# Two feed-forward blocks at the start of a token-mixing kernel: all of k first, z copied out by VectorE, other bank and DMA order

**Profile.** The page is one execution under the profiler, slowest core; times in us unless marked ns, Lnnn a source line. Parts: engine busy times, 40 slices in busy tenths (PEclk is TensorE's granted clock), DMA queues, the critical chain, the costliest instruction groups (busy, mean ns, idle before and its releaser), DMA issues.

```text
span 1247.0 us, 18080 instructions; the slowest of 8 cores (1239.5 to 1247.0 us)
## 1 busy us (share of the span) xinstructions
PE 1155.6 (93%) x5232; PEld 513.6 (41%) x5232; DVE 943.1 (76%) x1508; ACT 645.9 (52%) x960; POOL 336.0 (27%) x476
## 2 busy tenths in 40 slices
PE   2899998999989999899998999899998999989998
PEld 1344443444434444344443444344443444434443
DVE  3576798986756889898657688979765877989943
ACT  5756544573655455446535635446553555445621
POOL 5512352611111252431121116162001103526100
PEclk9899998999999999899998999989999999989999
DMA  9995010115331010103351101011434100101111
GB/s 172 191 167 82 9 27 1 34 43 152 102 76 35 0 35 1 26 18 97 98 152 27 26 1 34 1 34 33 122 100 119 26 10 9 27 1 35 38 64 68
DMA packets 106511, 71.54 MB, mean 57 GB/s; under 512 B 90928, under 2 KB 91056, under 8 KB 106416
## 3 DMA queue, kind: packets, MB, share of 16 engines
q1 hardware_dynamic: 98352, 55.71, 17.4%
q0 software_dynamic: 8064, 14.68, 7.8%
HBM read 46.26 MB, written 16.78 MB: 51 GB/s over the span
## 4 chain that ended last, share of the span: by engine, by line
PE 58%; DVE 17%; issue 9%; DMA 8%; ACT 4%; POOL 3%; DVEq 1%; SPq 0%; ACTq 0%; POOLq 0%
PE G L309 29%; PE G L322 14%; PE G L324 14%; DVE X L439 5%; DMA R<-x 3%; DMA fwvt_s<-fwvt 3%; ACT X L645 3%; DVE S L536 3%; DMA out<-R 2%; DVE G L542 2%; DVE S L496 1%; DVE small L427 1%; DVE small L428 1%; DVE R L549 1%; PE D L373 1%
## 5 line engine op out<-in xcount | busy, mean ns | idle before, releaser
L439 DVE SCALAR_TENSOR_TENSOR X<-zfm,small,X 128x512 bf16<-128x512 bf16 x448 | 317.4, 744 | 47.2 <-ACT X L645 47.2
L645 ACT ACTIVATE X<-zfm,sml_s 128x512 bf16<-128x512 bf16 x448 | 286.2, 709 | 15.5 <-PE G L309 15.5
L309 PE MATMUL G<-X,fwkt_s 128*128 128x512 bf16 x1024 | 229.3, 382 | 4.9 <-DVE X L439 4.3
L322 PE MATMUL G<-fwvt_s,E 128*128 128x512 bf16 x512 | 198.0, 387 | 13.9 <-DVE E L453 12.7
L595 ACT ACTIVATE ztm<-R,small 128x1024 bf16<-128x1024 f32 x96 | 118.5, 1236 | 154.7 <-POOL small L784 154.5
L322 PE MATMUL G<-fwrt_s,X 128*128 128x512 bf16 x512 | 195.0, 381 | 3.8 <-ACT E L677 3.4
L778 POOL TENSOR_SCALAR small<-small 128x1 f32<-128x1 f32 x96 | 24.8, 259 | 643.3 <-DVE small L430 642.9
L324 PE MATMUL G<-fwvt_s,E 128*128 128x512 bf16 x512 | 197.7, 386 | 0.0
L324 PE MATMUL G<-fwrt_s,X 128*128 128x512 bf16 x512 | 195.1, 381 | 0.0
L309 PE MATMUL G<-X,wrt_s 128*128 128x512 bf16 x512 | 133.6, 395 | 23.8 <-DVE X L439 23.8
L309 PEld LDWEIGHTS G<-X,fwkt_s 128*128 128x128 bf16 x1024 | 100.4, 98 | 129.8 <-issue 13.5
(11 more groups left out here) (59 smaller groups left out, 1233.5 us busy)
## 6 DMA issues: line engine op xcount, KB each, us to landing
R<-x SPq DMA_DIRECT2D x32, 512.0 KB, 3.9
out<-R SPq DMA_DIRECT2D x32, 512.0 KB, 2.8
fwkt_s<-fwkt POOLq DMA_DIRECT2D x8, 256.0 KB, 11.1
fwrt_s<-fwrt POOLq DMA_DIRECT2D x8, 256.0 KB, 21.2
fwvt_s<-fwvt POOLq DMA_DIRECT2D x8, 256.0 KB, 30.8
wkt_s<-wkt POOLq DMA_DIRECT2D x8, 256.0 KB, 18.2
wvt_s<-wvt POOLq DMA_DIRECT2D x8, 256.0 KB, 26.5
wrt_s<-wrt POOLq DMA_DIRECT2D x8, 256.0 KB, 34.9
```

The source lines that it names most:

```text
L309: last = t_.matmul(bank(f), w3[name][:, j, 128 * cc:128 * (cc + 1)], x[:, cc, :], start=cc == 0, stop=cc == 7)
L322: t_.matmul(bank(f), a, w3[name][:, cc, 0:512], start=cc == 0, stop=cc == 7)
L439: v.scalar_tensor_tensor(x, z3[seq_of(p)][:, cc, LEAD - 1:LEAD + BLK - 1], omu_ap(p, m, cc), x, ALU.mult, ALU.add).then_inc(vX, 1)
L645: s_.activation(xslot(p, m)[:, cc, :], z3[seq_of(p)][:, cc, LEAD:LEAD + BLK], AF.Identity, scale=mu_ap(p, m, cc)).then_inc(aM, 1)
```

**Old kernel.**

| what | value |
|---|---|
| median of 3 executions | 1250.06 us (lowest 1249.43) |
| profiled execution: time, span of the slowest core | 1248.53 us, 1247.0 us |
| spans of the 8 cores | 1239.5 to 1247.0 us |
| granted TensorE clock, mean | 0.977 to 0.982 |
| busy over the span | PE 93%, DVE 76%, ACT 52%, POOL 27% |
| chain of waits, by engine | PE 58%, DVE 17%, issue 9%, DMA 8%, ACT 4%, POOL 3% |

**Reference program.**

```python
x = x + 0.5 * ffn(layernorm(x))      # x: 16 x 2048 x 1024, f32
x = x + attn(layernorm(x))
x = x + 0.5 * ffn(layernorm(x))

def ffn(x):                          # same weights both times
    x_prev = shift_by_one_token(x)
    xr = mu_r * x + (1 - mu_r) * x_prev
    xk = mu_k * x + (1 - mu_k) * x_prev
    return sigmoid(xr @ W_r) * (square(relu(xk @ W_k)) @ W_v)
```

**Patch.** It acts on phases 0 and 1 and on the entry of phase 2.

- TensorE: k of phase 0, then k of phase 1, then r and v of phase 0, then r and v of phase 1. In each of the two k stages the first four chunks are computed together in four banks, channel chunk by channel chunk, as the mixes come; the last four one after the other. The transposes of phase 1 stand between the later chunks of phase 0.
- The transposed tiles go in turns to `Tp` and to the bank `D`. For phases 0 and 1 VectorE copies them out instead of ScalarE; for phase 2 it is ScalarE as before.
- The tokens of sequence 1 are asked for after chunk 1 of `fwkt` instead of chunk 5; GpSimd computes the norm factors between parts of `fwkt`.
- `ka` of phase 1 and one tile of tanh lie in the room of `wot`, whose load now waits for the last v tile of phase 1.
- The second mix of phase 2 has its last four chunks in the k stage of phase 2 (`late_mixes`).

```diff
+        def first_k_stage(p):
+            f0 = k_fill(p)
+            x = xslot(p, 0)
+            for j in range(4):
+                bank_free(f0 + j)
+                weight_ready(p, "fwkt", j)
+            for cc in range(8):
+                t_.wait_ge(vX, 8 * mix_no(p) + cc + 1)
+                for j in range(4):
+                    mm = t_.matmul(bank(f0 + j),
+                                   w3["fwkt"][:, j, 128 * cc:128 * (cc + 1)],
+                                   x[:, cc, :], start=cc == 0, stop=cc == 7)
+                    if cc == 7:
+                        mm.then_inc(sK, 1)
+            for j in range(4, 8):
+                if p == 0 and j == 4:
+                    transposes(1, 0)
+                    transposes(1, 1)
+                elif p == 0 and j < 7:
+                    transposes(1, j - 3)
+                chunk(p, 0, "fwkt", j, f0 + j).then_inc(sK, 1)
...
         for t in range(4):
             transposes(0, t)
-        for p in range(NPH):
+        first_k_stage(0)
+        first_k_stage(1)
+        ffn_rest(0)
+        ffn_rest(1)
+        for p in range(2, NPH):
...
+    def tbuf(n):
+        return D[:].bitcast(BF16) if n % 2 else Tp[:]
...
 # VectorE
+        def first_two():
+            for t in range(4):
+                stats(0, t)
+            for t in range(4):
+                evict_z(0, t)
+            for cc in range(8):
+                mix(0, 0, cc)
+            for t in range(4):
+                stats(1, t)
+            for t in range(4):
+                evict_z(1, t)
+            for cc in range(8):
+                mix(1, 0, cc)
+            for cc in range(8):
+                mix(0, 1, cc)
+            for j in range(8):
+                square(0, j)
+            for j in range(8):
+                square(1, j)
+                mix(1, 1, j)
+            for t in range(4):
+                gated_tile(0, t)
+                residual(0, t)
+                stats(2, t)
...
-            return p > 0 and is_attn(p - 1)
+            return p == 2 or p > 2 and is_attn(p - 1)
...
 # GpSimd
-        weight("fwkt", 0, 8)
+        weight("fwkt", 0, 2)
         g.wait_ge(sC, 16 * 3)
-        for t in range(4):
+        rstd(0, 0)
+        weight("fwkt", 2, 4)
+        for t in range(1, 4):
             rstd(0, t)
+        weight("fwkt", 4, 8)
         weight("fwrt", 0, 8)
-        weight("fwvt", 0, 8)
         for t in range(4):
             rstd(1, t)
+        weight("fwvt", 0, 8)
...
                 g.wait_ge(sT, 4 * PET)
+                g.wait_ge(sV, 8)
                 weight("wot", 0, 8)
...
 # SyncE
-                y.wait_ge(sW["fwkt"][5], 16)
+                y.wait_ge(sW["fwkt"][1], 16)
```

More of the change, by code:

```diff
@@ L82, with rv_order, k_fill, rv_fill @@
 VR = vr_fill()
+RV0 = ["r0", "r1", "r2", "v0", "r3", "v1", "v2", "v3"]
+RV = ["r0", "v0", "r1", "v1", "r2", "v2", "r3", "v3"]
+def rv_order(p):
+    return RV0 if p == 0 else RV
+def k_fill(p):
+    return 8 * p if p < 2 else fill_no(p)
+def rv_fill(p):
+    return 16 + 16 * p if p < 2 else fill_no(p) + 8
 def from_load(p):
@@ L133, in _build_nc @@
     idb = w_sb["wot"][:, 0:128]
+    ka_1 = w_sb["wot"][:, 128:128 + 8 * BLK]
+    th_2 = w_sb["wot"][:, 5120:5120 + 2 * C].bitcast(F32)
     G = [ps(f"G{k}", [128, 2 * BLK], F32) for k in range(RING // 2)]
@@ L154, in gj, with ka, th_place, th @@
         return Eb[:, 2 * BLK * j:2 * BLK * j + BLK]
[L156 to L161, removed]
+    def ka(p, j):
+        return (ka_1 if p == 1 else Eb)[:, BLK * j:BLK * (j + 1)]
+    def th_place(p, t):
+        return (0, 1, 2, 0)[t] if p == 0 else t % 2
+    def th(p, t):
+        k = th_place(p, t)
+        return th_2 if k == 2 else E[:, 4 * BLK + C * k:4 * BLK + C * (k + 1)]
+    def tbuf(n):
+        return D[:].bitcast(BF16) if n % 2 else Tp[:]
     def bank(f):
@@ L186, in rden_of, with rv_bank @@
         return X[slot_no(p, 0)][:].bitcast(F32)[:, 3 * BLK:4 * BLK]
+    def rv_bank(p, name):
+        return rv_fill(p) + 2 * rv_order(p).index(name)
     def vbank(p, j):
-        return bank(fill_no(p) + 8 + VR.index(f"v{j}"))
+        return bank(rv_fill(p) + VR.index(f"v{j}"))
     def rbank(p, j):
-        return bank(fill_no(p) + 8 + VR.index(f"r{j}"))
+        return bank(rv_fill(p) + VR.index(f"r{j}"))
     sW = {n: [sem(f"w_{n}{k}") for k in range(8)] for n in WNAMES}
@@ L217, in _build_nc @@
     aN = sem("z_normed")
-    aEv = sem("z_evicted")
+    aEv = sem("z_evicted_by_act")
     aZ = sem("z_before")
@@ L226, in _build_nc @@
     vS = sem("mean_var")
+    vEz = sem("z_evicted_by_dve")
     vX = sem("mixed")
@@ L240, in emptied, with of_k, of_rest @@
     def emptied():
-        out = []
-        for p in range(NPH):
+        def of_k(p):
+            return [(aK, 8 * p + j + 1) for j in range(8)]
+        def of_rest(p):
             fi, ai = ffn_no(p), attn_no(p)
-            out += [(aK, 8 * p + j + 1) for j in range(8)]
+            out = []
             if is_attn(p):
@@ L252, in emptied @@
             else:
-                for t in range(4):
-                    out += [(aTf, 4 * fi + t + 1)] * 2
-                    out += [(vU, 4 * fi + t + 1)] * 2
+                for name in rv_order(p):
+                    t = int(name[1])
+                    out += [(aTf if name[0] == "r" else vU,
+                             4 * fi + t + 1)] * 2
+            return out
+        out = of_k(0) + of_k(1) + of_rest(0) + of_rest(1)
+        for p in range(2, NPH):
+            out += of_k(p) + of_rest(p)
         return out
@@ L281, in bank_free, with tile_evicted @@
                 t_.wait_ge(*EMPTIED[f - RING])
+        def tile_evicted(n):
+            if n < 8:
+                t_.wait_ge(vEz, n + 1)
+            else:
+                t_.wait_ge(aEv, n - 7)
         def transposes(p, t):
@@ L285, in transposes @@
             t_.wait_ge(aN, n + 1)
-            if n > 0:
-                t_.wait_ge(aEv, n)
+            if n >= 2:
+                tile_evicted(n - 2)
             z = ztm[n % 2]
@@ L290, in transposes @@
             for cc in range(8):
-                last = t_.transpose(Tp[:, cc * 128:(cc + 1) * 128],
+                last = t_.transpose(tbuf(n)[:, cc * 128:(cc + 1) * 128],
                                     z[:, cc * 128:(cc + 1) * 128], idb)
@@ L328, in k_stage @@
         def k_stage(p, name):
-            f0 = fill_no(p)
+            f0 = k_fill(p)
             for j in range(8):
                 chunk(p, 0, name, j, f0 + j).then_inc(sK, 1)
[L332 to L337, removed]
+        def first_k_stage(p):
+            f0 = k_fill(p)
+            x = xslot(p, 0)
[17 more added lines that the diff above has]
+                chunk(p, 0, "fwkt", j, f0 + j).then_inc(sK, 1)
@@ L338, in ffn, with ffn_rest @@
+        def ffn_rest(p):
+            fi = ffn_no(p)
             t_.wait_ge(vX, 8 * (mix_no(p) + 2))
             x = xslot(p, 1)
-            for t in range(4):
+            for name in rv_order(p):
+                t = int(name[1])
                 c = slice(128 * t, 128 * (t + 1))
[L342 to L350, removed]
+                f = rv_bank(p, name)
+                if name[0] == "r":
+                    token_tile(p, t, f, lambda cc: x[:, cc, c],
+                               "fwrt").then_inc(sR, 1)
+                    if p == 1 and t == 0:
+                        transposes(2, 0)
+                        transposes(2, 1)
+                else:
+                    if t == 0:
+                        t_.wait_ge(vKa, 8 * fi + 8)
+                    token_tile(p, t, f, lambda cc: ka(p, cc)[:, c],
+                               "fwvt").then_inc(sV, 1)
+                    if p == 1 and t == 0:
+                        transposes(2, 2)
+                        transposes(2, 3)
@@ L352, in attn @@
         def attn(p):
-            f0, ai = fill_no(p) + 8, attn_no(p)
+            f0, ai = rv_fill(p), attn_no(p)
             def o_pair(f, t, cc):
@@ L402, in tensor_program @@
             else:
-                ffn(p)
+                k_stage(p, "fwkt")
+                ffn_rest(p)
     def vector_program(v):
@@ L442, in mix, with evict_z @@
                                    ALU.add).then_inc(vX, 1)
-        def late_mixes(p):
-            return p > 0 and is_attn(p - 1)
+        def evict_z(p, t):
+            n = 4 * p + t
+            v.wait_ge(sT, n + 1)
+            v.tensor_copy(z3[seq_of(p)][:, :,
+                                        LEAD + 128 * t:LEAD + 128 * (t + 1)],
+                          tbuf(n).rearrange("p (cc t) -> p cc t",
+                                            cc=8)).then_inc(vEz, 1)
+        def late_mixes(p):
+            return p == 2 or p > 2 and is_attn(p - 1)
@@ new lines, in square, with gated_tile, residual @@
+        def square(p, j):
+            v.wait_ge(aK, 8 * p + j + 1)
+            v.tensor_mul(ka(p, j), ka(p, j), ka(p, j)).then_inc(vKa, 1)
+        def gated_tile(p, t):
+            fi = ffn_no(p)
+            v.wait_ge(sV, 4 * fi + t + 1)
```

(126 more changed lines are left out.)

1 line of the change is left out of this document (removed).

**Forecast.** TensorE was taken to bound the kernel, with only its first 127 us changed. Phase 2 would begin 7.5 to 8 us sooner, less up to 1 us for late mixes: 1250 - 8 + 1 = 1243; predicted 1242 us, range 1236 to 1248.

**After the run.** Run time went up by 1.6%.

| | before | with the change |
|---|---|---|
| median, all executions | 1250.46 us | 1276.08 us |
| lowest | 1249.43 us | 1269.14 us |
| ratio, 95% interval | 1 | 1.0156 (1.0127 to 1.0186) |
| spans of the 8 cores | 1239.5 to 1247.0 us | 1256.5 to 1267.6 us |
| mean granted clock | 0.977 to 0.982 | 0.965 to 0.974 |

The median of 1276.08 us, like some of the later ones, has disturbed executions in it, which the ratios leave out. By the ratio the kernel is 1.6 per cent slower, some 19.5 us, where 8 us less was forecast.

The account below looks back on a forecast made before the run.

Parts of the forecast that it names:

- 2 to 3 us of waiting for sequence 1's first mixes: Between k's start and phase 2: TensorE waits 2 to 3 us, as sequence 1's last statistics should come some 8 us sooner.
- that sum: From k's start to phase 2: products 83.0 us, transposes 5, half-rate products 4 to 5, waiting 2 to 3; 95 us.
- The start: Transposes ahead of phase 0's k: rounds of about 1.3 us for 2.26 give about 3 us; k begins near 24.2 us.
- Phase 2's late mixes, charged with 0.5 to 1 us as four: Phase 2: VectorE takes over four mixes, 3.0 us; the k stage has some room, so 0.5 to 1 us is charged.
- VectorE runs close to full in attn phases: Attn phases: VectorE has little room there, but some in the k stage; used to size the 0.5 to 1 us charge.
- Nothing behind is changed, so the lead is carried to the end: Behind phase 2: the 8 us gained, less 1 us charged, last to the end: 1250 - 8 + 1 = 1243.
- The rival that the prediction named: fwkt's chunks 2 to 7 land late and VectorE-bound phase 2 swallows the rest: about 1253 us; no separate chance given.

**Why the prediction was wrong.**

The forecast was 1242 us, faster by 8 us; the kernel became 19.5 us slower.

**The step that failed: "2 to 3 us of waiting for sequence 1's first mixes".** The wait was sized by when the tokens and statistics come, and the waits in the code were not counted. The diff makes the mixes in a new order (k mix of phase 0, k mix of phase 1, second mix of phase 0), but numbers the waits on their two counters by phase, as the old order had it. A counter that is waited on as "at least n" says only how many steps were made, not which. So VectorE waited for ScalarE's 17th product where the 9th was its operand, and TensorE for VectorE's 17th mix where the 9th would do. TensorE stood idle for 11.36 us ahead of k of phase 1, where 2 to 3 us had been forecast, and then ran ten of the next 32 products at half rate, 9.1 us in place of 7.1. **This is the main cause of the outcome:** with the numbering corrected and nothing else changed, phase 2 began at 119.3 us in place of 133.2, and the kernel took 1.0038 of the time before in place of 1.0156, 14.7 of the 19.5 us. The numbers were also too low elsewhere: for the second mix of phase 0 VectorE waited for ScalarE's 9th product where the 17th is its operand, and TensorE for 16 mixes where it needs 24. That did no harm only because both engines had already waited for 24 just ahead, by the numbers that were too high. All that was needed to see it stood in the diff: for phase 1 the expression gives 17, and the list of VectorE's mixes has eight mixes ahead of it.

The total of that sum, which put the entry of phase 2 near 119 us, was met by luck. With the numbering corrected it was 119.3 us, but the start came some 2 us sooner than forecast, and the stretch from there to phase 2 took 97.0 us where 95 were forecast.

**The start was undersized, and for another reason.** It was said that two banks and VectorE's copy would bring the start of k forward by 3 us, to 24.2 us; it came at 22.4, 4.7 us sooner (medians of the cores, as are the next three numbers). The faster rounds of the four transposed tiles gave 1.1 us of it and what follows them 0.3. The other 3.3 us came from a term that was missing: the first norm ran at 11.56 us against 14.84 (slowest cores), since GpSimd now makes the first norm factor ahead of six of the eight parts of `fwkt`. The copy out of the bank takes VectorE 0.69 us where ScalarE took 1.01. The Trainium skill, page "VectorE: DVE Perf Modes", section "Why PSUM operands drop a tier", says that an operand in PSUM still allows VectorE its two-at-a-time mode for 16-bit data, and only that one. By that page's rates an estimate for 1024 elements is about 0.53 us and a fixed part; the trace's 0.69 us agrees.

**Phase 2's late mixes, charged with 0.5 to 1 us as four, were six more than before, and cost 5.9 us.** The flag in the diff moves four, which the prediction counted. Four others stand in the same diff ahead of the k stage in VectorE's order, but behind the last statistics of phase 1, and by then TensorE had begun phase 2 (133.70 us against 138.36 for the first of them). Of these eight, two fell behind TensorE's entry before the change too, so six were new. In the k stage before, VectorE had waited 0.37 us in each of the last two rounds and 1.49 us at the end, 2.2 us in all; six mixes of 0.744 us need 4.5. The step that needs the denominators came 4.4 us later in the phase, TensorE waited 3.4 us for the mixes of its first r chunk in place of 0.85, and eight r products followed at half rate. Phase 2 went from 59.0 to 64.9 us. With the mixes made as soon as their z was there it took 59.0 us again, and the kernel 1.0097 of the time before in place of 1.0156, 7 us less. The prediction saw that VectorE runs close to full in attn phases; it didn't put the room in this k stage beside the load. Making the mixes late also left VectorE idle for 5.8 us shortly before, from 114.4 to 120.2 us.

**"Nothing behind is changed, so the lead is carried to the end" failed.** Phases 3 to 22 took 1017.2 us in place of 1012.6, with not one instruction of theirs altered, and about the same was lost with the numbering corrected, with the mixes early and with both. With both, the lead of 6.1 us at phase 3 was 0.8 us at phase 23, and the ratio was 1.0004. What did it is the place of each instruction in VectorE's stream. VectorE has stops of 0.35 us, in which it waits for nothing that the profile shows, and they lie at fixed numbers of its stream, 128 instructions apart or a multiple of it. The change puts 16 instructions ahead of all later ones (eight copies and their waits), so each stop falls on other work. In phases 8 and 14, both attn phases, it now falls into the chain of the scans and lengthens a wait of TensorE from 1.72 to 2.07 us. Of 80 passes through these two phases with the longer wait (five kernels, eight cores), 31 then had a half-rate stretch and took 1.6 to 1.7 us more; of the 16 with the shorter wait in the kernel before none had, and none of the 32 in the two kernels with both corrections and tiny instructions. Adding 16 tiny instructions of 0.07 us to VectorE in the kernel before, in a 2 us wait at its start, made it slower by 0.45 per cent (0.32 to 0.58), with the same stop at the same instruction of phase 8; its phases 3 to 22 took 1018.3 us. Adding 16 or 64 of them to the kernel with both corrections (the numbering and the early mixes) brought phase 8 back to 59.1 us in all cores and made the kernel faster than before, 0.9976 (0.9965 to 0.9987) and 0.9969 (0.9956 to 0.9982). Phases 3 to 22 still took 1014.9 and 1015.3 us. How the loss spreads over the other phases wasn't followed: in the changed kernel phases 8 and 14 hold 3.5 of the 4.6 us (medians of the cores), but with both corrections only 1.0 of 5.3.

Behind these stops the traces show the fetching of instructions: on the queue that the profile calls "instruction" a packet of 8 KB starts 0.5 to 0.7 us behind the numbered place in phase 8, in all eight kernels. No run changed the fetching itself, so that it makes the stops rests on their place and spacing. The Trainium skill, page "Runtime: NRT & Kernel Launch", section "Instruction fetch mechanics", says that an engine's instructions come by DMA in blocks of 256, and that crossing a block is "mostly hidden". The traces agree that the fetch goes in blocks; for VectorE here they show 128 instructions and 8 KB, and a stop of 0.35 us at the crossing that isn't hidden where a chain of dependent steps runs through it.

**The rival that the prediction named was the wrong one.** It had weights come late and phase 2, bound by VectorE, swallow the rest, 1253 us. The weights came in time: TensorE has no wait for a transfer in the first 215 us after the change. Phase 2's growth was a part of the outcome, and the counters, which were the larger part, weren't thought of.

**What to carry to other kernels.**

When a diff changes the order in which an engine makes its steps, write the steps down in the new order and check each wait on their counter against it. Too high a number is slow, and the trace shows it as a consumer that starts one whole group after its first operand; too low a number lets an engine read an operand that isn't there yet, and here the one hid the other. A mix or copy that is moved into another stage costs nothing only up to the idle time that the engine has in that stage (here 2.2 us), and it has to be counted from the moment at which TensorE enters the stage. A difference of under half a per cent between two versions of a long unrolled kernel can come from the number of instructions alone: before crediting or blaming an edit for it, time one of the versions with a few tiny instructions added where the engine waits anyway.

**What the runs showed of the hardware.**

- Sixteen VectorE instructions of about 0.07 us, in a wait at the start of a kernel of 1250 us, moved its time by +5.6 us in one version and, in a wait of another version, by about -3.5 us (by the ratios: 1.0045 against 1, and 0.9976 against 1.0004).
- VectorE stops for 0.35 to 0.37 us at places of its instruction stream that lie 128 instructions, or a multiple, apart, waits on counters included: numbers 699, 1211, 1595, 1979, 2235, 2875 and 3003 in five kernels. A packet of 8 KB starts on the instruction queue 0.5 to 0.7 us behind number 1211 in all eight kernels. Where the engine is still busy with the step ahead, the stop costs nothing: so at 44.3 us into phase 8 of the kernel before.
- TensorE's granted clock stayed at the higher of its two levels, 2.4 GHz, behind a wait of 1.72 us in each of the 16 passes of the kernel before through phases 8 and 14; behind waits of 2.07 to 2.10 us there were half-rate stretches in 31 of 80. One of them, in core 1 of the changed kernel, lasted from 489.83 to 493.20 us.
- VectorE copies a bank of 128 x 1024 16-bit values from PSUM to SBUF in 0.69 us, ScalarE in 1.01 us.
